# Norms, rotations and a residual sum moved about in a two-layer post-norm transformer kernel

**Trace summary.** The page is one execution under the profiler, slowest core; times in us unless marked ns, Lnnn a source line. Parts: engine busy times, 40 slices in busy tenths (PEclk is TensorE's granted clock), DMA queues, the critical chain, the costliest instruction groups (busy, mean ns, idle before and its releaser), DMA issues. The chain is left out here.

```text
span 747.7 us, 10199 instructions; the slowest of 8 cores (732.2 to 747.7 us)
## 1 busy us (share of the span) xinstructions
PE 678.7 (91%) x3844; PEld 568.1 (76%) x3844; DVE 555.4 (74%) x735; ACT 456.1 (61%) x566; POOL 411.5 (55%) x279
## 2 busy tenths in 40 slices
PE   7987789999999999998999998999796999894895
PEld 6875767888888877787888898988586876573784
DVE  2778689999998987979789876158786466556655
ACT  1554499999998897988889943323132434533521
POOL 3685167788888778676566762288666222220110
PEclk9999999999999999999999999999898999897798
DMA  7963078777767857666868632066984950416301
GB/s 207 287 234 87 17 176 187 190 201 196 206 181 184 209 169 200 167 197 158 181 171 223 197 129 99 1 218 197 293 234 143 244 124 1 132 55 212 124 17 56
DMA packets 36835, 121.55 MB, mean 163 GB/s; under 512 B 5521, under 2 KB 7857, under 8 KB 34482
## 3 DMA queue, kind: packets, MB, share of 16 engines
q1 hardware_dynamic: 36434, 120.09, 58.3%
q10 hardware_dynamic: 352, 0.82, 0.4%
HBM read 113.51 MB, written 7.34 MB: 162 GB/s over the span
## 5 line engine op out<-in xcount | busy, mean ns | idle before, releaser
L739 PE MATMUL l_ps<-xT,nf_w 128*128 128x512 f32 (+1 forms) x1080 | 238.3, 382 | 11.7 <-DVE xT L574 4.2
L739 PEld LDWEIGHTS l_ps<-xT,nf_w 128*128 128x128 f32 x1080 | 196.9, 190 | 52.9 <-issue 8.1
L323 POOL TENSOR_TENSOR nf_w<-stage,nf_w 128x1024 fp32r<-128x1024 f32 x65 | 157.2, 2418 | 5.2
L321 POOL CAST nf_w<-stage 128x1024 fp32r<-128x1024 f32 x65 | 69.5, 1070 | 108.2 <-DVE stage L314 103.2
L815 PE MATMUL l_ps<-l_inter,nf_w 128*128 128x512 f32 x462 | 105.2, 389 | 2.1 <-POOL l_inter L678 2.1
L815 PEld LDWEIGHTS l_ps<-l_inter,nf_w 128*128 128x128 f32 x462 | 86.6, 188 | 20.5 <-POOL l_inter L678 2.5
L302 DVE SCALAR_TENSOR_TENSOR l_ps<-nf_below,l_ps 128x1024 f32<-128x1024 f32 x61 | 74.8, 1226 | 22.5 <-ACT l_ps L293 22.0
L924 POOL TENSOR_TENSOR wide<-stage,wide 128x1024 fp32r<-128x1024 f32 x24 | 59.2, 2489 | 51.1 <-ACT wide L919 43.2
L293 ACT ACTIVATE l_ps<-nf_code 128x1024 f32<-128x1024 int32 x82 | 80.2, 1009 | 0.0
L308 DVE SCALAR_TENSOR_TENSOR l_ps<-stage,l_ps 128x1024 f32<-128x1024 f32 x61 | 75.0, 1229 | 6.4
L314 DVE TENSOR_TENSOR stage<-l_ps,nf_scale 128x1024 f32<-128x1024 f32 x61 | 74.7, 1224 | 2.1
(11 more groups left out here) (160 smaller groups left out, 1049.4 us busy)
## 6 DMA issues: line engine op xcount, KB each, us to landing
nf_scale<-in_scales SPq DMA_DIRECT2D x130, 256.0 KB, 4.8
nf_code<-in_codes SPq DMA_DIRECT2D x44, 512.0 KB, 5.7
stage<-in_qkv_w SPq DMA_DIRECT2D x12, 1024.0 KB, 6.2
v<-in_codes SPq DMA_DIRECT2D x21, 512.0 KB, 5.6
l_k<-between_k SPq DMA_DIRECT2D x24, 256.0 KB, 6.3
v<-in_attn_mask SPq DMA_DIRECT2D x8, 512.0 KB, 15.1
between_k<-o_rows SPq DMA_DIRECT2D x16, 256.0 KB, 2.8
stage<-in_o_w SPq DMA_DIRECT2D x8, 512.0 KB, 5.6
```

The source lines that it names most:

```text
L321: self.nc.gpsimd.tensor_copy(slot[:, HI, :], self.value(u)).then_inc(self.w_hi, 1)
L323: self.nc.gpsimd.tensor_tensor(slot[:, LO, :], self.value(u), slot[:, HI, :].bitcast(F32), ALU.subtract).then_inc(self.w_lo, 1)
L739: mm = nc.tensor.matmul(ps[:, m, tokens], nf_w[:, u % weights.W_SLOTS, wa, kt * P:(kt + 1) * P], xT[:, wb, kt, tokens], start=(kt == 0 and ...
```

**Old kernel.**

| what | value |
|---|---|
| median of 3 runs | 749.88 us (748.83 to 765.31) |
| profiled execution | 749.41 us; span of its slowest core 747.7 us |
| busy over the span | PE 678.7 us, DVE 555.4, ACT 456.1, POOL 411.5 |
| 92 to 440 us (decoded products) | PE busy 338.17 of 348 us, granted clock 1.00 |
| 60 to 92 us (first norm, turning) | PE busy 24.24 of 32 us, clock 0.89 |
| 484 to 580 us (projections, rotations) | PE busy 84.11 of 96 us, DVE 69.05, POOL 67.96, clock 0.94 |
| 664 to 696 us (output projection, norm) | PE busy 19.10 of 32 us, clock 0.81 |
| DVE L1290, product out of PSUM, 128x512, mean | 685 ns |
| DVE L1294, sum within SBUF, 128x512, mean | 1472 ns |
| DVE L1298, low part within SBUF, 128x512, mean | 1486 ns |
| POOL L924, low part of weights, 128x1024, mean | 2489 ns |
| POOL L678, low part, 128x512 | 1.30 us |
| PE L1537, output projection, step from one product to the next near 675 us | 0.23 us |
| PE L1545, eight turning products of 128x128 | 1.97 us |
| DVE L1320, residual sum, 128x1024 | 1.22 us |
| ACT L140, first norm after attention | starts at 690.80 us |

**Computes.**

```python
x = layernorm(x + x @ (weight * block_mask).T)
x = layernorm(x + (silu(x @ Wg.T) * (x @ Wu.T)) @ Wd.T)   # Wg, Wu, Wd decoded from 4-bit codes and scales
q, k, v = x @ wq, x @ wk, x @ wv                          # 32 heads of 32
q, k = rotary(q), rotary(k)                # o0 = x0*c - x1*s;  o1 = x0*s + x1*c
x = layernorm(x + softmax(causal(q @ k.T / sqrt(32))) @ v @ wo)
w = softmax over 8 experts of sum(x@Wq.T * x@Wk.T) / sqrt(32)
x = layernorm(x + x @ W.T + b + sum_e w_e * (x @ A_e.T) @ Bm_e)
```

**Change tried.** Seven edits. (1) In the first layer, linear steps 0 to 5 of tile 3's second half come before the turning of tile 0, step 6 before that of tile 1, step 7 behind (before: 0 to 3, 4, 5 to 7). (2) The low part of turned tile 1 is made before the second chain of small norm steps. (3) GpSimd's low part of decoded unit 1 also waits for the end of the first norm chain. (4) `split_lo` subtracts in two pieces of 512 columns. (5) A rotation writes the two sine products back into PSUM, so both sums read one operand from PSUM; TensorE's reuse of that PSUM waits for all six steps. (6) The residual of own tile 0 is added in PSUM by two products with the identity, and the norm reads PSUM; its statistics come behind the first four of eight `qhk` pieces. (7) TensorE ends the projection of own tile 0 sooner: six steps of tile 1 move behind it, four of these ahead of `turn(0)` and two, with the last two, behind it.

```diff
--- before.py
+++ after.py
@@ -313,13 +313,15 @@
         dve.wait_ge(self.scale_loaded[u % 2], 32 * (u // 2 + 1))
         self.nc.vector.tensor_tensor(self.value(u), self.third(u), self.scale[:, u % 2, :], ALU.mult).then_inc(self.scaled, 1)
 
-    def split(self, pool, u):
+    def split(self, pool, u, behind=None):
         slot = self.w[:, u % self.W_SLOTS]
         pool.wait_ge(self.scaled, u + 1)
         if u >= self.W_SLOTS:
             pool.wait_ge(self.unit_done, u - self.W_SLOTS + 1)
         self.nc.gpsimd.tensor_copy(slot[:, HI, :], self.value(u)).then_inc(self.w_hi, 1)
         pool.wait_ge(self.w_hi, u + 1)
+        if behind:
+            pool.wait_ge(*behind)
         self.nc.gpsimd.tensor_tensor(slot[:, LO, :], self.value(u), slot[:, HI, :].bitcast(F32),
                                      ALU.subtract).then_inc(self.w_lo, 1)
 
@@ -346,7 +348,7 @@
     ramps_at = lambda k: [divmod(n, RAMPS) for n in range(RAMPS_UNTIL[k], RAMPS_UNTIL[k + 1])]
     unit_after = {1: 0, 4: 1}
     WARM = (10, 24)
-    DEFERRED = (0, 4, 5)
+    DEFERRED = (0, 6, 7)
     LINEAR_PASSES = ((HI, HI), (LO, HI), (HI, LO))
 
     silu_at = {(2 * c + 4 if c else 3, 2): c for c in range(CH)}
@@ -598,9 +600,8 @@
                 x1_split_lo(0)
                 dve.wait_ge(y_ready, 5)
                 ln_y.end(3, y_tile(3)).then_inc(ln_y.steps, 1)
+                x1_split_lo(1)
                 ln_y.moments(dve, 1, 2, 2)
-                for t in range(1, 2):
-                    x1_split_lo(t)
                 ln_y.on_vector(dve, 1, 3, x1[:, 3, :], y_tile(3))
                 weights.join_below(dve, IN_X)
                 weights.join(dve, IN_X)
@@ -685,7 +686,8 @@
                 for u in range(UNITS):
                     if u in product_of:
                         inter_parts(product_of[u])
-                    weights.split(pool, u)
+
+                    weights.split(pool, u, (ln_y.steps, ln_y.STEPS) if u == IN_X - 1 else None)
                 units.split_lo(pool, 0)
 
                 pool.wait_ge(tail_ready, 3)
@@ -921,8 +923,12 @@
     def split_lo(self, pool, u):
         for half in range(2):
             pool.wait_ge(self.hi, 2 * u + half + 1)
-            self.nc.gpsimd.tensor_tensor(self.w_half(u, LO, half), self.raw_half(u, half),
-                                         self.w_half(u, HI, half).bitcast(F32), ALU.subtract).then_inc(self.lo, 1)
+            for part in range(2):
+
+                cols = slice(part * BANK, (part + 1) * BANK)
+                m = self.nc.gpsimd.tensor_tensor(self.w_half(u, LO, half)[:, cols], self.raw_half(u, half)[:, cols],
+                                                 self.w_half(u, HI, half)[:, cols].bitcast(F32), ALU.subtract)
+            m.then_inc(self.lo, 1)
 
 
 def load_heads(sp, n, q_in, k_in, q_sb, k_sb, loaded):
@@ -1107,6 +1113,7 @@
         h_turned, h_hi, h_lo, y_ready, half_sum, sum_ready, out_stored = (
             sem(n) for n in ("h_turned", "h_hi", "h_lo", "y_ready", "half_sum", "sum_ready", "out_stored"))
         ln_o = LayerNorm(nc, ctx, "l1_ln", o_added, OWN_N)
+        PIECES_EARLY = 4
         ln = LayerNorm(nc, ctx, "lora_ln", sum_ready, OWN_N, ln_o)
         r = [x[:, t, :] for t in OWN_TILES]
         tokens = lambda q: SEQ if q % 2 else OWN
@@ -1260,7 +1267,7 @@
                 head_part(HEADS // FOUR - 1)
                 for p in range(QHK, LIN):
                     piece_part(p)
-                ln_o.scalar(act, 0, 0, r[0])
+                ln_o.scalar(act, 0, 0, r[0], ps_y[0])
                 tile_hi(0)
                 for p in range(LIN, B_PIECE + 1):
                     piece_part(p)
@@ -1283,16 +1290,22 @@
                     n, table = tokens(q), k_table if q % 2 else q_table
                     dve.wait_ge(units.used, q + 1)
                     even, odd = (ps_qk(q)[:, ab, 0:n] for ab in range(2))
-                    for ab in range(2):
-                        if q:
-
-                            dve.wait_ge(out_lo, 2 * q - 1 + ab)
-                        v.tensor_tensor(rot[:, 2 * ab, 0:n], even, table[:, ab, :], ALU.mult).then_inc(rotated, 1)
-                        v.tensor_tensor(rot[:, 2 * ab + 1, 0:n], odd, table[:, 1 - ab, :], ALU.mult).then_inc(rotated, 1)
-                    for ab in range(2):
-                        dve.wait_ge(rotated, 6 * q + 4 + ab)
-                        v.tensor_tensor(rot[:, 2 * ab, 0:n], rot[:, 2 * ab, 0:n], rot[:, 2 * ab + 1, 0:n],
-                                        ALU.add if ab else ALU.subtract).then_inc(rotated, 1)
+                    first, second = (rot[:, 2 * ab, 0:n] for ab in range(2))
+                    if q:
+
+                        dve.wait_ge(out_lo, 2 * q - 1)
+                    v.tensor_tensor(first, even, table[:, 0, :], ALU.mult).then_inc(rotated, 1)
+                    if q:
+                        dve.wait_ge(out_lo, 2 * q)
+                    v.tensor_tensor(second, odd, table[:, 0, :], ALU.mult).then_inc(rotated, 1)
+
+                    dve.wait_ge(rotated, 6 * q + 2)
+                    v.tensor_tensor(odd, odd, table[:, 1, :], ALU.mult).then_inc(rotated, 1)
+                    v.tensor_tensor(even, even, table[:, 1, :], ALU.mult).then_inc(rotated, 1)
+                    dve.wait_ge(rotated, 6 * q + 3)
+                    v.tensor_tensor(first, first, odd, ALU.subtract).then_inc(rotated, 1)
+                    dve.wait_ge(rotated, 6 * q + 4)
+                    v.tensor_tensor(second, second, even, ALU.add).then_inc(rotated, 1)
                     for ab in range(2):
                         dve.wait_ge(out_hi, 2 * q + ab + 1)
                         v.tensor_tensor(rows[:, q % 2, LO, ab, 0:n], rot[:, 2 * ab, 0:n],
@@ -1317,8 +1330,14 @@
 
                 def add_o(n):
                     dve.wait_ge(o_ready, n + 1)
-                    v.tensor_tensor(r[n], ps_y[n], r[n], ALU.add).then_inc(o_added, 1)
+                    v.tensor_tensor(r[n], ps_y[n], r[n], ALU.add).then_inc(o_added, n + 1)
                     ln_o.vector(dve, n, n, r[n])
+
+                def norm_o(n):
+                    dve.wait_ge(o_ready, n + 1)
+                    ln_o.begin(n, ps_y[n])
+                    ln_o.end(n, ps_y[n]).then_inc(ln_o.steps, 1)
+                    ln_o.moments(dve, n, n, 1)
 
                 def tile_lo(n):
                     dve.wait_ge(x_hi, n + 1)
@@ -1394,9 +1413,11 @@
                 for f in range(HEADS // FOUR - 2, HEADS // FOUR):
                     head_outputs(f)
                     head_rest(f)
-                for p in range(QHK, LIN):
+                for p in range(QHK, QHK + PIECES_EARLY):
                     piece_rest(p)
-                add_o(0)
+                norm_o(0)
+                for p in range(QHK + PIECES_EARLY, LIN):
+                    piece_rest(p)
                 tile_lo(0)
                 add_o(1)
                 for p in range(LIN, PIECES):
@@ -1454,7 +1475,7 @@
                             maxima.scores(pe, SCORES_IN[q, kt])
                         if kt == 0 and q >= 2:
 
-                            pe.wait_ge(rotated, 6 * (q - 2) + 4)
+                            pe.wait_ge(rotated, 6 * (q - 2) + 6)
                         if kt % (KT // 2) == 0:
                             pe.wait_ge(units.lo, 2 * u + 1 + kt // (KT // 2))
                         for ab in range(2):
@@ -1474,7 +1495,7 @@
                             pe.wait_ge(units.lo, 2 * u + 2)
                         if m == 1:
 
-                            pe.wait_ge(rotated, 6 * (QK_UNITS - 2) + 4)
+                            pe.wait_ge(rotated, 6 * (QK_UNITS - 2) + 6)
                         elif m:
 
                             pe.wait_ge(v_taken, m)
@@ -1609,15 +1630,20 @@
                 outputs(HEADS // FOUR - 2, TILES - 1)
                 for t in range(TILES):
                     outputs(HEADS // FOUR - 1, t)
-                for kt in range(6):
-                    project_o(1, (0,), kt)
+                for half in range(2):
+
+                    cols = slice(half * BANK, (half + 1) * BANK)
+                    nc.tensor.matmul(ps_y[0][:, cols], ident[:], r[0][:, cols], start=False, stop=False)
                 project_o(0, (0, 1), 6)
                 project_o(0, (0, 1), 7).then_inc(o_ready, 1)
                 for kt in range(5, KT):
                     project_o(1, (1,), kt)
-                project_o(1, (0,), 6)
+                for kt in range(4):
+                    project_o(1, (0,), kt)
+                turn(0)
+                for kt in range(4, 7):
+                    project_o(1, (0,), kt)
                 project_o(1, (0,), 7).then_inc(o_ready, 1)
-                turn(0)
                 experts(0)
                 for kt in range(KT // 2):
                     linear(0, kt, (0, 1))
```

**After the run.** New time over old: 0.9754, so faster.

The changed kernel took 734.94 us in the median of four runs (730.01 to 798.9); the kernel before, in the same series, took 749.54 us. The ratio is 0.9754, 95% interval 0.9732 to 0.9776. The forecast was 735 us, 729 to 742.

What follows compares the result with a forecast made beforehand. The prediction took TensorE, idle for VectorE or a norm in the three stretches touched, to bound the kernel. Gains of 6 + 4 + 5.3 = 15.3 us gave a forecast of 735 us, range 729 to 742.

Steps and rivals of the forecast that it cites:

- TensorE bounds all three stretches and the decoded products carry a head start: Whole kernel: TensorE idles for VectorE or a norm; decoded products keep it busy 338 of 348 us, carrying gains through.
- First layer, forecast 6 us: First layer: waits of 3.54 us before turning and 4.22 us before gate/up shrink to about 1.9 us idle; 6 us gained.
- Rotations, forecast 4 us: Rotation stage: waits of 2.94 and 6.10 us each lose 1.5 us, stores start about 1 us earlier; 4 us gained.
- an extra us or two: Whole kernel: possible further gain from less time at the lower clock, or loss to ScalarE's order; outside the sum.
- Output projection, forecast 5.3 us: Output projection: ScalarE's last conversion then sets the normalization, which moves from 690.8 to about 685.3; 5.3 us gained.
- The residual sum by TensorE: Output projection: the 1.22 us addition becomes two TensorE products of about 0.9 us, within the 5.3 us gain.
- the halved subtractions would delay the low parts: Rotations, strongest way to slower: 48 GpSimd pieces contend with VectorE at the SBUF; about 765 us, slower chance 0.02.
- the sum of 15.3 us: Whole kernel: total predicted gain, 6 us first layer plus 4 us rotations plus 5.3 us output projection.

**Why the prediction came out right in the total and wrong in two of its parts.**

**The main cause.** The kernel became 2.5% faster (ratio 0.9754) because TensorE stands idle less, and runs less at its lower clock behind the waits, in stretches where it waited on VectorE or a norm. In medians of the eight cores the first layer became 6.7 us shorter, the rotations 8.4 us, and the rest of the kernel, from attention on, 3.0 us net. With the first layer's edits alone put back the ratio was 0.9881 (740.0 us), with the rotations' alone 0.9878 (741.3 us), with the output projection's alone 0.9755 (733.8 us). So each of the first two parts is shown by the time, and the third by its stages alone. By the stages the rotations are the largest part; the times don't tell the first two apart. The decoded products between them became 1.5 us shorter too, which lies within their scatter between cores.

**That TensorE bounds all three stretches and the decoded products carry a head start: right.** With the gate/up products starting 6.6 us later again, the decoded products took 399.1 us, not less than the 397.1 us with the change.

**First layer, forecast 6 us: measured 6.7.** A two-element norm step of VectorE took 2.22 us while GpSimd subtracted, and 0.16 us once GpSimd was held back; the first turning's wait of 3.5 us went, and 1.91 us of the next 4.22 us stayed, as forecast. Of the 6.7 us about 5 are idle time. The rest is the clock, which stood in no term of the forecast's sum: the first 24 gate/up products took 4.51 us before and 3.14 us after. What each of the three edits gives isn't shown. The Trainium skill, "SBUF — State Buffer", section "Who interferes with whom", says that a VectorE instruction with two SBUF inputs contends with a GpSimd instruction that reads SBUF; the 2.22 and 0.16 us agree.

**Rotations, forecast 4 us, measured 8.4: the step that failed, mis-sized by half.** The forecast took 1.5 us off each of two waits, for shorter low parts, and 1 us for earlier stores. The last wait did shrink by about that (6.24 to 4.58 us on one core, from 6.1 to 6.2 us down to 4.2 to 5.3 us on all), behind a pair of low parts that took 4.29 us and then 2.4 to 3.4 us. But the earlier ones, of about 3 us on VectorE or up to 4.4 us on the loads of stored heads, vanished on most cores: the idle time in the stage fell from 11.2 to 5.8 us. And the clock was left out of the sum, told of only as "an extra us or two": after a wait of 3.02 us TensorE ran its next 3.2 us at 0.51 of full speed, and without that wait it stayed at 1.00. The stage's mean clock rose from 0.95 to 0.98, which took 3 us off its busy time (81.6 to 78.4 us in the median). The Trainium skill, "TensorE: Matmul & The Clock Gate", Part 1, says that idleness takes the array to 1.2 GHz; the trace agrees.

**Why the rotations gained: both edits, by one mechanism.** VectorE's operations with two SBUF inputs wait while GpSimd subtracts. Sums from PSUM did not wait (679 ns instead of 1551, in the mean of the eight cores), but with whole GpSimd subtractions the low parts behind them then waited more, 1869 ns instead of 1612. Halving GpSimd's instructions as well brought the longest low part from 2.90 to 1.80 us and the mean to 1485 ns. So over the whole stage the low parts, from which the forecast took its 1.5 us a wait, became only 0.13 us shorter each, and the sums 0.87 us; the low parts' gain lies in front of the last wait. The stage took 92.8 us in the kernel before (93.8 with both edits put back), 89.5 us with the halves alone, 89.8 with the PSUM sums alone, 84.4 us with both. The same page of the Trainium skill, "SBUF — State Buffer", says that VectorE with at most one SBUF input, outside its 2-port modes, does not contend with GpSimd; the 679 ns agree.

**Output projection, forecast 5.3 us: the second step that missed, too large.** The first turning did come 5.9 us sooner in its stage, for the forecast's reason: ScalarE's DMA-fed conversions set the norm's start. (The rows that the forecast used, 690.8 and 685.3 us, give 5.5 rather than 5.3 us.) But the last part of the kernel took some of it back, and that was not counted. TensorE still waited 3 to 5 us, and then ran the turning and the twelve products placed behind it at a clock of 0.5 to 0.7, so that 5.7 instead of 4.3 us passed before the expert products. The expert products no longer ran at the lower clock (48 took 9.41 us before, 7.26 after), but they caught up with the linear weights, whose low parts TensorE now waits for (3.5 us on the slowest core, 0.9 before). In the last stage TensorE was busy for 1.3 us less and idle for 3.0 us more, and it grew by 1.5 us. With that part put back, the three stages took 2.2 us more; the kernel's ratio, 0.9755, doesn't show it.

**The residual sum by TensorE, counted as part of the way: worth nothing.** With only this sum back on VectorE the kernel took 732.6 us at a ratio of 0.9733, no slower, since VectorE was still ready 0.2 to 2.1 us before ScalarE had ended its conversions. The two products with the identity took 1.98 us together, ahead of a wait that hid them.

**That the halved subtractions would delay the low parts and make the kernel slower (765 us) did not come.** Forty-eight halves took GpSimd 1.39 us each instead of 2.49 for a whole, 65.0 instead of 59.2 us of busy time in all, and TensorE's wait on them was 1.3 us in total on the slowest core.

So the sum of 15.3 us was near the 18.4 us that the ratio gives (749.5 x 0.0246) because one term was too small and another too large, which is luck. It is luck too that the median of 734.94 us lies on the forecast of 735: it is the middle between 731.74 and 738.14 us, and the ratio gives 731.1 us.

**What to carry to other kernels.**

Where VectorE and GpSimd share a stage, count VectorE's operations with two SBUF inputs that TensorE waits for: read one operand from PSUM where it already lies there, and cut GpSimd's instructions as well, since each alone gave 3 to 4 us of the 8 to 9 here, and the sums alone handed a part of their wait to the low parts. Price an idle stretch of TensorE with the slow stretch behind it, and an earlier start with what the next stage's loads allow. Before an operation is moved off an engine, look which engine was ready last; here it was the third.

**What the runs showed of the hardware that was not expected.**

- On core 1 after the change, a wait of 2.39 us ended at 523.18 us, and the granted clock was 0.78 to 527 us and 0.72 to 530 us. Twelve 128x512 products from 524.17 us on took 4.38 us; twelve of the same shape took 2.90 us from 543.88 us on.
- With VectorE's sums freed of the wait and GpSimd's subtractions left whole, a part of the wait moved to the low parts: over the eight cores the sums went from 1551 to 679 ns and the low parts from 1612 to 1869 ns.
- The longest low part of 128x512 went with the length of GpSimd's instruction: 2.90 us beside subtractions of 2.49 us, 1.80 us beside those of 1.39 us, where the shortest took 0.68 us.
